# Class products in float32 column groups, key products by quarters, and first query panels in the probability buffers of a one-layer vision-transformer kernel

## The chip, the cores and the metric

The kernel runs on the 8 cores of one Trainium2 chip. Each core handles 4 of the 32 images; the cores exchange nothing. The metric is the device time of the slowest core in microseconds (us). Each core has a matrix engine (PE, with its weight loads shown apart as PEld), a vector engine (DVE), a scalar engine (ACT), GpSimd (POOL) and an engine that here only issues DMA transfers (SP).

## The reference

```
h = tok(log_dt, Lambda, x, 1024)              # 32 images x 128 tokens x 1024
h = concat([cls_tok repeated, h], axis=1)     # 129 tokens per image
h = h + attn(layernorm(h), wq, wk, wv, wo)    # 32 query heads, 8 key heads of 32
h = h + ffn(layernorm(h), bases, alphas)      # W_q = sum_k alphas_k * bases_k, 1024 x 1024

# in attn, s = 129 positions, all inside the first 128 or the last 128 of any query:
q, k = q*cos + rotate_half(q)*sin, k*cos + rotate_half(k)*sin
attn = softmax(where(allowed, q @ k.T / sqrt(32), NEG))
out = (attn @ v) @ wo.T
```

`tok` is a state-space kernel: for each of 128 token rows, the real part of a sum over 64 modes of a weight times a power series in 1024 positions. The class token is the same for all images, so its value and key rows are computed once per core.

## The kernel before

**Prelude.** `prelude` builds the token rows in 16 steps (`STEPS`) of 8 rows for 4 images. In a step POOL (L416, L417) and DVE (L676, L677, L680) make factors, PE multiplies them (L718), ACT copies the product out of the accumulator (L493, `evicted`), and SP stores it to DRAM as `x_tok` (L336). Four steps make a quarter, 128 rows. SP reads a quarter back in row order (`load_quarter`, L99) so that its rows can be normalised. The first two quarters (with the class row, tiles `t` = 0, 1, 2 in the code) are normalised on ACT inside the steps: sum (L507), squares (L515), POOL's power (L404), scaling (L524). PE then transposes them (L737) and ACT and DVE split the result into a rounded high part `th` (L487) and a remainder `tl` (L663). The tables `START`, `SQUARE`, `NORM`, `TURN_AFTER`, `SPLIT_AFTER`, `STORE_AFTER`, `ROWS_AFTER` say after which step each piece is put; every engine executes its own list strictly in the written order. In the gaps PE also builds the feed-forward weights (L698), which SP stores as `wf` (L313).

**Transformer.** `schedule` returns one list of steps; each engine goes through this list and executes its own share of each step, in this order. The steps that matter here are:

- `ns`, `n`: statistics (DVE L1177 to L1182, POOL power L1043) and normalisation (DVE L1194) of tiles 2 and 3, the last two quarters; `x`: their transposes (PE L1352) with the high (ACT L1115) and low split (DVE L1251).
- `cv`, `ck`: value and key product of the class row; `cvt`, `ckt`: turning them into columns. Before, PE multiplies the class column, broadcast to 128 columns, in three passes (high by high, high by low, low by high) over 8 blocks of 128, 24 products of 256 columns (`three`, L1318).
- `kp`, `k`: the key product of a block of 128 key columns; `kp` covers the first two quarters of the rows (24 products of 256 columns), `k` the last two.
- `q`: query product of 128 query columns with all 512 rows (24 products of 512 columns), followed by the rotary step on DVE (L1204, L1205) and POOL (L1091, L1094); `v`: the value product of an image.
- `split`, `low`: high (ACT L1111) and low part (DVE L1237 or POOL L1053) of a weight panel of 1 MB. The panels are: 0 values, 1 keys, 2 to 5 queries, 6 to 9 output, 10 to 13 feed-forward. They are loaded by SP in turn into two buffers, `stage0` and `stage1` (L1009), each load behind the low part of the panel that was there before.
- `sc`, `ex`, `t`, `pv` and others: the attention in eight units; `sc` of the first unit (PE L1412) waits until the rotary step of the fourth query product is done.

Panels 0 and 1 are loaded and split (ACT L533) in the prelude; DVE makes the low part of panel 1 (L682) and POOL that of panel 0 (L422) at the end of the prelude. The operands of `three` are float32 numbers rounded to the matrix engine's single-pass format (the profile prints all as f32); products of unrounded float32 operands appear as two passes each, with twice as many records.

## Time and profile before

| | |
|---|---|
| median of 3 runs | 319.73 us (319.47 to 321.24) |
| the profiled execution | 321.19 us, span of its slowest core 319.3 us |
| PE busy | 265.7 us, 83% of the span |
| DVE busy | 206.8 us, 65% |
| ACT busy | 163.5 us, 51% |
| POOL busy | 153.9 us, 48% |
| chain of work that ended last | PE 65%, DVE 9%, POOL 9%, ACT 6% |

The span runs from the first to the last instruction on the slowest core; the execution's own time has 1.9 us around it. Matrix products are pipelined, so the records of a run of products overlap: the pace of a run is its length divided by the number of products, not the mean duration of one. A granted clock of 1.00 means 2.4 GHz, 0.50 means 1.2 GHz, and a value between is a mean over a stretch in which both occurred.

### The profile page before, as it was taken

What the parts mean: (1) busy time and instruction counts of PE and PEld (TensorE: products, weight loads), DVE (VectorE), ACT (ScalarE), POOL (GpSimd) and SP (SyncE); (2) the same over time, 40 slices, a digit from 0 to 9 for tenths busy, and PEclk for the clock granted to TensorE, in tenths of its full rate; (3) what the DMA queues carried; (4) which work ended last, traced back from release to release, by engine and by line L of the source; (5) the groups of instructions that cost most, each with busy time, mean ns of one, the idle gap of its engine ahead of it and who ended that gap; (6) DMA issues with size and microseconds to landing.
All of it is one profiled execution on the core that took longest, in us unless ns stands there. A gap on an engine that the chain in (4) does not pass through costs nothing.

```text
span 319.3 us, 7669 instructions; the slowest of 8 cores (314.6 to 319.3 us)
## 1 busy us (share of the span) xinstructions
PE 265.7 (83%) x3084; PEld 239.1 (75%) x3084; DVE 206.8 (65%) x373; ACT 163.5 (51%) x446; POOL 153.9 (48%) x127
## 2 busy tenths in 40 slices
PE   0086439586499999999998599999999989999996
PEld 0086438475499988997877278877987879999996
DVE  0999978779846744376959966896897754421111
ACT  2899816187616040047868758877987624210000
POOL 3568999979920475831596772100010336660000
PEclk9999557789989999999999869999999999999999
DMA  4958999565474484302133023000000030511111
GB/s 115 373 129 297 338 293 305 160 221 150 110 191 161 134 260 134 133 0 68 67 131 133 14 118 134 2 2 0 3 1 2 2 131 2 181 38 49 35 49 51
DMA packets 17203, 37.66 MB, mean 118 GB/s; under 512 B 9840, under 2 KB 12432, under 8 KB 13840
## 3 DMA queue, kind: packets, MB, share of 16 engines
q1 hardware_dynamic: 15872, 28.76, 30.0%
q0 software_dynamic: 1152, 8.39, 7.3%
q8 instruction: 25, 0.41, 0.6%
q14 instruction: 10, 0.08, 0.1%
q10 hardware_dynamic: 144, 0.02, 0.1%
HBM read 24.57 MB, written 8.40 MB: 103 GB/s over the span
## 4 chain that ended last, share of the span: by engine, by line
PE 65%; DVE 9%; POOL 9%; ACT 6%; issue 5%; DMA 5%; ACTq 0%; DVEq 0%; POOLq 0%; SPq 0%
PE pI L1318 34%; PE pS L1318 16%; PE pT L1423 4%; PE pO L1440 2%; PE pS L1412 2%; DMA logdt<-in_log_dt 2%; POOL work L416 2%; POOL after_queries L1053 2%; POOL C L385 1%; ACT pr L1139 1%; DMA wfs<-x_tok 1%; PE pI L1352 1%; POOL work L417 1%; DMA x_tok<-xk 1%; PE pW L718 1%
## 5 line engine op out<-in xcount | busy, mean ns | idle before, releaser
L1139 ACT ACTIVATE pr<-pr,top 128x128 f32<-128x128 f32 x128 | 49.5, 393 | 22.7 <-DVE top L1264 22.7
L1318 PE MATMUL pI<-w,th 128*128 128x256 f32 x208 | 39.2, 288 | 1.3 <-DVE x L1303 1.2
L698 PE MATMUL pW<-pick,base 128*128 128x32 bf16 x768 | 21.3, 183 | 22.4 <-POOL pick L367 17.3
L698 PEld LDWEIGHTS pW<-pick,base 128*128 128x128 bf16 x768 | 20.6, 101 | 23.0 <-POOL pick L367 17.4
L1303 DVE TENSOR_TENSOR x<-pI,x 128x256 f32<-128x256 f32 x37 | 15.6, 421 | 32.5 <-PE pI L1318 32.5
L718 PE MATMUL pW<-work 128*64 128x64 f32 x512 | 21.8, 249 | 16.6 <-DVE work L680 8.1
L1318 PEld LDWEIGHTS pI<-w,th 128*128 128x128 f32 x208 | 32.2, 191 | 2.5 <-DVE x L1303 1.5
L718 PEld LDWEIGHTS pW<-work 128*64 128x64 f32 x512 | 19.9, 161 | 18.2 <-issue 13.2
L1091 POOL TENSOR_TENSOR rs<-rs,rope 128x512 f32<-128x512 f32 x9 | 15.5, 1721 | 30.7 <-DVE rs L1205 19.2
L1318 PE MATMUL pI<-w,tl 128*128 128x256 f32 x104 | 29.4, 282 | 0.0
L1151 ACT ACTIVATE pt<-pT 128x512 f32<-128x512 f32 x32 | 18.9, 590 | 20.2 <-PE pT L1423 16.4
L1318 PE MATMUL pI<-wh,th 128*128 128x256 f32 x96 | 29.2, 304 | 0.0
L1318 PE MATMUL pI<-wh,tl 128*128 128x256 f32 x96 | 27.8, 290 | 0.0
L1318 PE MATMUL pI<-wl,th 128*128 128x256 f32 x96 | 27.8, 290 | 0.0
L1080 POOL COPY last_tokens<-rec 128x512 f32<-128x512 f32 x8 | 6.8, 853 | 38.2 <-DVE rec L1272 38.2
L1139 ACT ACTIVATION_READ_ACCUMULATOR pr<-pr,top 128x1 f32 x128 | 24.5, 192 | 0.0
L1260 DVE TENSOR_TENSOR pr<-pS,mask 128x512 f32<-128x512 f32 x32 | 21.6, 674 | 2.0 <-PE pS L1412 2.0
L1264 DVE TENSOR_REDUCE top<-pr 128x4 f32<-128x516 f32 x32 | 22.1, 691 | 1.1
L1318 PEld LDWEIGHTS pI<-wh,th 128*128 128x128 f32 x96 | 19.1, 199 | 4.2 <-issue 4.2
L1423 PE MATMUL pT<-ident,pr 128*128 128x128 f32 x128 | 20.1, 281 | 2.6 <-ACT pt L1151 2.4
L1318 PE MATMUL pI<-th,w 128*128 128x512 f32 x64 | 20.8, 396 | 0.0
L1318 PEld LDWEIGHTS pI<-w,tl 128*128 128x128 f32 x104 | 19.8, 191 | 0.0
(245 smaller groups left out, 775.1 us busy)
## 6 DMA issues: line engine op xcount, KB each, us to landing
stage<-in_panels SPq DMA_DIRECT2D x10, 1024.0 KB, 7.1
base<-in_bases POOLq DMA_DIRECT2D x8, 1024.0 KB, 9.9
wf<-wfs SPq DMA_DIRECT2D x4, 1024.0 KB, 7.4
stage<-wf SPq DMA_DIRECT2D x4, 1024.0 KB, 5.6
x<-x_tok SPq DMA_DIRECT2D x4, 512.0 KB, 11.7
out_tokens<-x SPq DMA_DIRECT2D x16, 128.0 KB, 1.9
x_tok<-xk SPq DMA_DIRECT2D x10, 128.0 KB, 4.4
wfs<-x_tok SPq DMA_DIRECT2D x2, 512.0 KB, 4.3
```

Of the source, the lines that this page charges most:

```text
L416: G_.tensor_tensor(b_view(B2[i % DEEP]), *b_product(C2, D2, i), ALU.mult).then_inc(b2_ready, 1)
L698: last = nc.tensor.matmul(pW[n % 2 if n < LATE else 1][:, i, OB * b:OB * (b + 1)], base[n % NBASE][:, b, P * i:P * (i + 1)], pick[:, NPART ...
L718: last = nc.tensor.matmul(pK[i % 2][64 * r:64 * r + NB * NA, q * NBT:(q + 1) * NBT], G[u][:, h * NB * NA:(h + 1) * NB * NA], b[u][:, h * N ...
L1080: nc.gpsimd.tensor_copy(recb.rearrange("p (m j d) -> p m j d", m=4, j=4), rec[u % 2][:].rearrange("p (j m) -> p m j", m=4).unsqueeze(3) .b ...
L1091: nc.gpsimd.tensor_tensor(both(rs[r % 2][:]), both(rs[r % 2][:]), sin, ALU.mult).then_inc(sin_done, 1)
L1139: last = nc.scalar.activation(v, v, ACT.Exp, scale=-1.0, bias=top[par][:, 4 * j + m:4 * j + m + 1], accum_out=sums[par][:, 4 * j + m:4 * j ...
L1151: nc.scalar.activation(pt[j][:], pT[:], ACT.Copy).then_inc(pt_copied, 1)
L1260: V_.tensor_tensor(v, four(pS[j]), mask[:].unsqueeze(1).broadcast_to([P, 4, T]), ALU.add).then_inc(masked, 1)
L1264: V_.tensor_reduce(tops(top[par], j), with_zero(pr[par], j), AX.X, ALU.min).then_inc(top_ready, 1)
L1303: V_.tensor_tensor(res, bank[:, 0:PW], res, ALU.add).then_inc(item_taken, 1)
L1318: last = nc.tensor.matmul(out, lhs(a, i), rhs(b, i), start=(i == blocks.start and k == 0), stop=(i == blocks.stop - 1 and k == 2))
L1423: last = nc.tensor.transpose(pT[:, m * T:(m + 1) * T], pr[u % 2][:, c:c + T], ident[:])
```

## The change

- The class row is no longer split into high and low parts; its transposed column is copied as one float32 column (`c32`). `cv` and `ck` become 8 products each in unrounded float32, straight from the loaded panel: the 8 blocks go in turn to four groups of 32 output rows, so that four partial sums lie side by side in the accumulator. ACT copies them out (into `pt2`), and `cvt` and `ckt` become products with a constant column of 1/32 (`share`) that add the four groups; for `cvt` another product makes the broadcast value row.
- The key product is cut into four quarters per block instead of two halves: 8 steps of 24 products with 128 columns each.
- In the list, `cv`, `ck` and the key products of the first two quarters come first, the statistics of tile 3 come behind `cvt` and `ckt`.
- Panels 2 and 3 are loaded into the (still unused) probability buffers `pr0`, `pr1`. The low part of panel 0 moves from POOL at the end of the prelude to DVE behind the second query product; panel 4 is loaded into `stage0` behind it.
- In the prelude, tiles 1 and 2 get row buffers of their own, the second quarter is read back after step 8 instead of 9, the last `wf` store of the prelude goes after step 9 instead of 6, tiles 1 and 2 are scaled one step later, and DVE makes the low rows of tile 1 before the low part of panel 1.

The core of the diff:

```diff
-    SQUARE, NORM, RSTD = 1, 2, 5
+    SQUARE, NORM, RSTD = 1, (2, 3, 3), 5
     TURN_AFTER = (8, 11, STEPS - 1)
     HIGH_AFTER = (8, 12, STEPS - 1)
-    LOW_AFTER = 11
     after = lambda i, lag: [t for t, first in enumerate(START) if min(first + lag, STEPS - 1) == i]
     before = lambda i, lag: [t for t, first in enumerate(START) if min(first + lag, STEPS) == i]
     PANEL_AFTER = (0, 1)
-    SPLIT_AFTER = (9, 5)
+    SPLIT_AFTER = (10, 5)
     CHUNK_AFTER = {2: LATE, 5: LATE + 1}
-    STORE_AFTER = {1: 2, 6: 3}
-    ROWS_AFTER = {4: 0, 9: 1, 12: 2}
+    STORE_AFTER = {1: 2, 9: 3}
+    ROWS_AFTER = {4: 0, 8: 1, 12: 2}
...
-        rows = [mem["xn"][0]] + [wfs[t % 2][:].rearrange("p i n -> p (i n)")[:, 0:D] for t in range(2)]
+        rows = [mem["xn"][0]] + [sb(f"rows{t}", [P, D]) for t in range(2)]
...
-                    sp.wait_ge(wf_stored[q % 2], 32)
...
-            pool.wait_ge(mem["split_high"], 2)
-            pool.wait_ge(key_low, 1)
-            G_.tensor_tensor(mem["w0"][:, 1].rearrange("p i n -> p (i n)"), mem["stage"][0][:],
-                             mem["w0"][:, 0].rearrange("p i n -> p (i n)").bitcast(F32),
-                             ALU.subtract).then_inc(mem["split_low"], 2)
...
+                    if t == 0:
+                        nc.scalar.activation(mem["c32"][:, 4 * half:4 * half + 4],
+                                             pX[half][:, 0:4 * CW].rearrange("p (i c) -> p i c", i=4)[:, :, 0],
+                                             ACT.Copy).then_inc(high_ready, 1)
+                        continue
...
+            low_parts(1)
             dve.wait_ge(mem["split_high"], 1)
             V.tensor_tensor(mem["w1"][:, 1].rearrange("p i n -> p (i n)"), mem["stage"][1][:],
                             mem["w1"][:, 0].rearrange("p i n -> p (i n)").bitcast(F32),
                             ALU.subtract).then_inc(key_low, 1)
-            low_parts(1)
...
-    s = [("ns", 2), ("n", 2), ("ns", 3), ("ck",), ("kp", 0), ("n", 3)] + x(2) + [("kp", 1)] + x(3) + [("split", 2)]
-    s += [("cv",), ("ckt",), ("cvt",), ("low", 2), ("k", 0), ("split", 3), ("k", 1), ("q", 0), ("low", 3), ("q", 1)]
+    s = [("cv",), ("ck",), ("kp", 0, 0), ("kp", 0, 1), ("ns", 2), ("kp", 1, 0), ("kp", 1, 1)]
+    s += [("n", 2)] + x(2) + [("kp", 2, 0), ("kp", 2, 1), ("split", 2), ("cvt",), ("ckt",), ("ns", 3), ("low", 2), ("n", 3)] + x(3)
+    s += [("k", 0), ("split", 3), ("k", 1), ("q", 0), ("low", 3), ("q", 1), ("low", 0)]
...
+        stage_of = lambda n: pr[n - K_PANEL - 1][:, 0:IC * PW] if n in (K_PANEL + 1, K_PANEL + 2) else stage[n % 2][:]
...
+                if n == K_PANEL + 1:
+
+                    for k in range(2):
+                        sp.wait_ge(mem["wf_stored"][k], 32)
+                elif n == K_PANEL + 3:
+                    sp.wait_ge(value_low, 1)
+                    sp.wait_ge(class_ready, 1)
+                elif n == K_PANEL + 4:
+                    sp.wait_ge(mem["key_panel_low"], 1)
+                    sp.wait_ge(class_ready, 2)
+                elif n > K_PANEL + 4:
+                    sp.wait_ge(split_low, n - 3)
                 need(sp, sum_ready, min(n - 2, F_PANEL - 1) - O_PANEL + 1)
                 src = io["panels"][n] if n < F_PANEL else io["wf"][n - F_PANEL].rearrange("p i n -> p (i n)")
-                sp.dma_start(stage[n % 2][:], src).then_inc(panel_loaded[n % 2], 16)
+                sp.dma_start(stage_of(n), src).then_inc(panel_loaded[n % 2], 16)
...
+                    if panel == V_PANEL:
+
+                        dve.wait_ge(split_high, 2)
+                        V_.tensor_tensor(wl[0].rearrange("p i n -> p (i n)"), stage[0][:],
+                                         wh[0].rearrange("p i n -> p (i n)").bitcast(F32), ALU.subtract).then_inc(value_low, 1)
+                        continue
...
-            def key_part(block, quarters):
+            def key_part(block, quarter):
                 W = (wh[place_of(K_PANEL)], wl[place_of(K_PANEL)])
-                out = item_banks[BANK["k", block]][:].rearrange("p (b q h) -> p b q h", b=NB, q=4)[:, :, quarters, :]
-                rows = [t[:].rearrange("p i (b q h) -> p i b q h", b=NB, q=4)[:, :, :, quarters, :] for t in X]
+                out = item_banks[BANK["k", block]][:].rearrange("p (b q h) -> p b q h", b=NB, q=4)[:, :, quarter, :]
+                rows = [t[:].rearrange("p i (b q h) -> p i b q h", b=NB, q=4)[:, :, :, quarter, :] for t in X]
...
+                        last = nc.tensor.matmul(bank[:, 2 * kb:2 * kb + 2], row[:, P * kb:P * (kb + 1)],
+                                                mem["share"][:].broadcast_to([P, 2]), start=True, stop=True)
+                    if kind == "cvt":
+                        last = nc.tensor.matmul(bank[:, KVW:2 * KVW], mem["share"][:].broadcast_to([P, P]), row[:],
+                                                start=True, stop=True)
...
+                    raw = V_PANEL if kind == "cv" else K_PANEL
+                    bank = item_banks[6 + raw]
+                    pe.wait_ge(mem["class_column_ready"], 2)
+                    pe.wait_ge(panel_loaded[raw], 16)
+                    for i in range(IC):
+                        rows = slice(CW * (i % 4), CW * (i % 4) + CW)
+                        last = nc.tensor.matmul(bank[rows, 0:KVW], mem["c32"][:, i:i + 1].broadcast_to([P, CW]),
+                                                stage[raw][:, PW * i:PW * (i + 1)], start=(i < 4), stop=(i >= 4))
+                    last.then_inc(class_ready, 1)
```

DVE around tile 3, before: two statistics and the class copies (`pI` and `pS` are accumulator banks). The rows begin with the normalisation of tile 2.

```order
L1194 TENSOR_SCALAR xn<-xn,mv,rstd 128x1024
L1177 BN_STATS stats<-xn 128x6 x2
L1181 BN_AGGR mv<-stats 128x2
L1182 TENSOR_SCALAR mv<-mv 128x1
L1281 COPY last_tokens<-pI 128x256
L1194 TENSOR_SCALAR xn<-xn,mv,rstd 128x1024
L1251 TENSOR_TENSOR tl<-pS,th 128x16x32 x2
```

DVE at the same place, after (`pt` holds the class rows, `wl<-pr,wh` is the low part of panel 2):

```order
L1219 TENSOR_SCALAR xn<-xn,mv,rstd 128x1024
L1280 TENSOR_TENSOR tl<-pI,th 128x16x32
L1280 TENSOR_TENSOR tl<-pS,th 128x16x32
L1313 COPY pt<-pT 128x256
L1314 COPY vcol<-pT 128x2
L1317 COPY ctop<-vcol 128x64
L1311 TENSOR_SCALAR kcls<-pO 128x2
L1202 BN_STATS stats<-xn 128x6 x2
L1206 BN_AGGR mv<-stats 128x2
L1207 TENSOR_SCALAR mv<-mv 128x1
L1266 TENSOR_TENSOR wl<-pr,wh 128x2048
L1219 TENSOR_SCALAR xn<-xn,mv,rstd 128x1024
```

The statistics of tile 3 stood ahead of the low rows of tile 2; they now stand behind the four class copies, and the low part of panel 2 has come between them and the normalisation of tile 3.

PE at the entry of the transformer, after (`pT<-stage,c` and `pO<-stage,c` are the class products, `pS<-th,w` and `pS<-tl,w` the key products); before, this place held 24 products `pI<-w,ch` or `pI<-w,cl` of 128x256 and then key products of 128x4x64:

```order
L735 MATMUL pW<-ident,rows 128x128 x8
L1337 UNCONDITIONAL_BRANCH
L1440 MATMUL pT<-stage,c 32x256 x8
L1440 MATMUL pO<-stage,c 32x256 x8
L1345 MATMUL pS<-th,w 128x4x32
L1345 MATMUL pS<-tl,w 128x4x32
```

Both class products and four key steps now stand ahead of the transposes of tile 2.

SP from the last prelude load on, before and then after (`stage`, `pr` and `x` are the targets):

```order
L99 DMA xn<-x_tok 96x1024
L1001 UNCONDITIONAL_BRANCH
L99 DMA xn<-x_tok 32x1024
L1009 DMA stage<-in_panels 128x2048 x3
L1012 DMA x<-x_tok 128x1024 x4
L1009 DMA stage<-in_panels 128x2048 x5
```

```order
L99 DMA xn<-x_tok 96x1024
L1007 UNCONDITIONAL_BRANCH
L99 DMA xn<-x_tok 32x1024
L1026 DMA pr<-in_panels 128x2048 x2
L1026 DMA stage<-in_panels 128x2048
L1029 DMA x<-x_tok 128x1024 x4
L1026 DMA stage<-in_panels 128x2048 x5
```

The order of the loads is the same; panels 2 and 3 go to `pr`, and panel 4, the single `stage` load, now waits for the low part of panel 0 on DVE.

## Rows read from the trace of the kernel before

**Rows 1.** Windows: us, busy us by engine, granted clock (PEclk), DMA share, GB/s.

```profile
86.00:90.00 4.00, 3.79 (x19) 3.79 (x20) 2.30 (x6) 1.90 (x5) 3.73 (x4) 0.57 0.29 66
90.00:100.00 10.00, 10.00 (x88) 10.00 (x87) 5.43 (x11) 2.33 (x5) 0.55 (x1) 1.00 0.86 262
```

**Rows 2.** Chain that ended last, by time: start us, us, what.

```profile
84.92 1.25 ACT wfs L524
...
88.06 3.60 PE pI L1318 x24
91.66 2.88 PE pS L1318 x24
...
98.28 0.87 PE pI L1352 x8
99.15 2.82 PE pS L1318 x24
...
102.98 5.75 PE pS L1318 x48
108.72 5.47 PE pI L1318 x24
...
136.26 1.10 PE pS L1412 x32
...
195.74 0.99 PE pO L1440 x8
```

**Rows 3.** Timeline of ACT, POOL, DVE, PE: start, us, instruction, [idle before, releaser].

```profile
77.64 1.06 ACT L507 ACTIVATE D1a<-wfs 128x1024 f32<-128x1024 f32 x1 [0.72 <-DMA wfs<-x_tok]
...
80.09 1.06 POOL L417 TENSOR_TENSOR work<-U,phase 128x512 f32<-128x512 f32 x1
81.89 2.67 POOL L404 TENSOR_TENSOR p_rstd<-p_var,minus_half 128x1 f32<-128x1 f32 x1 [0.74 <-ACT p_var L518]
...
81.86 2.28 DVE L682 TENSOR_TENSOR w<-stage,w 128x2048 fp32r<-128x2048 f32 x1
...
86.21 1.84 PE L737 MATMUL pW<-ident,wfs 128*128 128x128 f32 x8 [2.83 <-ACT wfs L524]
```

**Rows 4.** Weight loads (PEld) by form in three windows: busy us, mean ns.

```profile
L1318 PEld LDWEIGHTS pS<-after_queries,ch 128*32 128x32 f32 x16 | 1.4, 109 | 0.0
...
L718 PEld LDWEIGHTS pW<-work 128*64 128x64 f32 x128 | 4.2, 138 | 3.5 <-DVE work L677 2.0 <-issue 1.5
...
L1318 PEld LDWEIGHTS pS<-th,w 128*128 128x128 f32 x32 | 5.0, 191 | 0.0
```

**Rows 5.** Timeline of PEld and PE: short products behind wide loads, then narrow loads.

```profile
68.79 0.57 PEld L737 LDWEIGHTS pW<-ident,xn 32*128 32x128 f32 x8
...
283.19 0.29 PE L1318 MATMUL pS<-after_queries,ch 128*32 128x128 f32 x2
...
284.45 0.28 PE L1318 MATMUL pS<-after_queries,ch 128*32 128x128 f32 x2
```

**Rows 6.** Timeline of DVE and POOL: tile 3, then POOL's last rotary addition ahead of `sc`.

```profile
94.35 1.29 DVE L1177 BATCH_NORM_STATS2 stats<-xn 128x6 f32<-128x512 f32 x2 [3.55 <-DMA xn<-x_tok]
...
96.74 0.81 DVE L1194 TENSOR_SCALAR xn<-xn,mv,rstd 128x1024 f32<-128x1024 f32 x1 [0.32 <-POOL rstd L1043]
...
99.38 1.29 DVE L1251 TENSOR_TENSOR tl<-pI,th 128x512 fp32r<-128x512 f32 x2 [0.63 <-ACT th L1115]
...
96.15 0.55 POOL L1043 TENSOR_TENSOR rstd<-mv,minus_half 128x1 f32<-128x1 f32 x1 [6.20 <-DVE mv L1182]
...
133.35 1.29 POOL L1094 TENSOR_TENSOR QT<-QT,rs 128x512 f32<-128x512 f32 x1
```

**Rows 7.** Timeline of SP, ACT and DVE: load of panel 4, its split, a low part.

```profile
105.63 0.33 SPq L1009 DMA_DIRECT2D stage<-in_panels  x1
...
112.94 1.92 ACT L1111 ACTIVATE w<-stage 128x2048 fp32r<-128x2048 f32 x1 [9.50 <-DMA stage<-in_panels]
...
103.32 2.28 DVE L1237 TENSOR_TENSOR wl<-stage,wh 128x2048 fp32r<-128x2048 f32 x1
```

More of the change, by code:

```diff
@@ L357, in _ @@
             G_.memset(mem["minus_half"][:], -0.5).then_inc(half_ready, 1)
+            G_.memset(mem["share"][:], 1.0 / CW).then_inc(mem["share_ready"], 1)
             for c in range(NBASE):
@@ L518, in _ @@
                     nc.scalar.activation(var[r], squares[r], ACT.Identity, bias=signs[r, 10:11]).then_inc(var_ready, 1)
-                for t in after(i, NORM):
+                for t in (t for t, first in enumerate(START) if first + NORM[t] == i):
                     r = tile_rows(t)
@@ L730, in _ @@
                     for half in range(2):
-                        need(pe, low_ready, 2 * (t - 1) + half + 1)
+                        if t == 1:
+                            pe.wait_ge(high_ready, half + 1)
+                        elif t == 2:
+                            pe.wait_ge(low_ready, half + 1)
                         r = tile_rows(t)
@@ L754 @@
 STATS = {"ns": "n", "ms": "m"}
-ITEMS = ("x", "cv", "cvt", "ck", "ckt", "v", "k", "q", "o", "oc", "y", "f", "fc")
+ITEMS = ("x", "cvt", "ckt", "v", "k", "q", "o", "oc", "y", "f", "fc")
 def schedule():
@@ L844, in banks_of @@
                 continue
+            if step[0] in ("cvt", "ckt"):
+                bank[step], before[step] = (6 if step[0] == "cvt" else 7), None
+                continue
             turn = (turn + 1) % (2 if i in attention else 4)
@@ L1044, in _ @@
                                             ALU.pow).then_inc(rstd_ready, 1)
+                if step == ("low", K_PANEL + 2):
+                    pool.wait_ge(split_low, 2)
+                    for k in range(XK):
+                        pool.wait_ge(mem["tok_stored"][k], 16 * len(range(k, STEPS, XK)))
+                    pool.wait_ge(mem["rows_turned"], 6)
+                    for t in pr:
+                        nc.gpsimd.memset(t[:].rearrange("p (n k) -> p n k", k=TZ)[:, :, T:TZ], 0.0).then_inc(zeros_ready, 1)
                 if kind == "low" and step[1] not in VECTOR_SPLITS:
@@ L1223, in _ @@
                 if kind in STATS:
-                    statistics(step)
                     if step == ("ns", 2):
                         mem["low_of_last_rows"]()
+                    statistics(step)
                 elif kind in ("n", "m"):
@@ L1368, in item @@
                 elif kind == "k":
-                    last = key_part(step[1], KEY_PARTS[1])
+                    pe.wait_ge(item_taken, ITEM["x", 3, 1] + 1)
+                    last = key_part(step[1], 3)
                 elif kind == "q":
```

78 lines of the change are left out of this document (38 added, 40 removed).

## The prediction

> **What bounds the kernel now.** I read the table of windows first, to see where PE is the bound; then the chain of waits in order of time, for what stands there; then the timelines of the other engines around its gaps; last the weight loads by form, because the change alters the shape of products. From 90 to 100 us PE and its weight loads are busy all the time at the full clock, while from 86 to 90 the granted clock is a mean of 0.57, both levels mixed [rows 1]. From 88.06 us on, the chain is PE alone, without a break, through class products, key products, transposes and queries up to the first scores at 136.26 [rows 2]. Ahead of that, PE sat idle for 2.83 us (83.38 to 86.21) until ACT had scaled the last prelude rows, and those transposes then took 1.84 us where the same eight take 0.87 at the full clock [rows 2, 3]. So two things are worth time here: what makes that tail late, and PE's own work between 86 and 136. Everything behind the first scores hangs on that moment and is the same in both kernels, so I work out the change of the start of the queries (108.72) and of the scores (136.26).
>
> **The change, part by part.**
>
> *Tail of the prelude.* ACT waited 0.72 us at 77.64 for the rows that now are read back a step earlier and without a 1 MB store ahead of them, so the row sums start 0.7 us earlier and the variance is there at about 81.2 instead of 81.89. POOL's power then took 2.67 us, beside DVE's low part of panel 1 (81.86, 2.28 us), where the same operation takes 0.55 elsewhere [rows 3, 6]. DVE now makes the low rows of tile 1 first, so the power runs alone, from 81.2 (POOL's last product ends at 81.15) to 81.7. ACT's scaling ended 1.6 us behind it (84.56 to 86.17) [rows 2, 3], so the rows are ready at 83.3, and PE's last prelude product ends at 83.38. The transposes start at 83.4 instead of 86.21: 2.8 us won, and it can't be more, since PE's own products end there; if the read comes as late as before, 2.1. With no idle time ahead of it PE keeps the full clock: 0.87 instead of 1.84. They end at 84.3.
>
> *Class products.* Removed: 3.60 and 2.82 us [rows 2]. Added: 8 products of 256 columns in four column groups. The nearest row has 4 products with 32 weight columns and 512 columns each, in four groups: 8 records in 0.99 us [rows 2]. Twice as many of half the length: 1.0 us each, PE at 86.3. The four groups running one after another would make it 4 us each; that row shows them side by side. The rest of the class work, 8 short passes at the pace of a weight load (0.12, below) and two of 256 columns at 0.25, is 1.45 us; before, 1.0 lay between the end of `cv` (101.97) and the last key products (102.98).
>
> *Key products by quarters.* Before: 96 products of 256 columns, 5.75 us for 48, 0.120 each [rows 2]. Now: 192 of 128 columns. If a product costs what its columns cost, nothing changes: 128 columns behind narrow loads of 32 weight columns ran at (284.45 - 283.19)/21 = 0.060 us [rows 5]. But each product loads its own 128 weight columns. Loads took 109, 138 and 191 ns for 32, 64 and 128 weight columns [rows 4]: a constant and 0.85 ns a column, so 109 ns of loading for 128 columns, which a product of 256 columns just covers and one of 128 doesn't. What happens when the load is longer than the product is seen in eight transposes of 32 columns behind loads of 128: the eight loads took 0.57 [rows 5], up to 0.07 each, where a quarter of a 128-column transpose (0.87/8 = 0.109, [rows 2]) would be 0.03; loads set the pace there. I take 0.120, the pace of the 256-column run. The bounds are 0.060 and 0.122, the load of 0.109 with the 0.013 by which the 256-column run exceeds 256 columns at 2.4 GHz. Then 24 products are 2.87 us, eight parts 23.0 us instead of 11.5. The first four run from 86.3 to 97.8. Their inputs are there: DVE came to the low part of panel 1 at 81.86; with low rows of 1.3 ahead of it and its own 2.28 it is done at 85.4 [rows 3, 6], and PE needs it at 86.3.
>
> The Trainium skill, "TensorE: Matmul & The Clock Gate", section on the back-to-back issue gap, gives about 81 ns per product for a stream of load and product pairs of 128 columns. By it eight parts would be 8 x 24 x 0.081 = 15.6 us, 7.4 less than mine. The same section's 131 ns at 512 columns isn't borne out here, where 24 such products took 5.47 us [rows 2].
>
> *Waits that appear on PE.* Each engine goes through the list in order. (a) The key products of the third quarter stand directly behind the transposes of tile 2 and need their low rows; from the start of such transposes to the end of the low rows is 2.4 us (98.28 to 100.67) [rows 2, 6], so they start at 100.2 and end at 105.95; before, other products covered this. The class columns follow until 107.4. (b) DVE reaches the statistics of tile 3 only behind `cvt` and `ckt`; their copies, four small operations, end at about 108.0, an estimate of 0.6 (none to 0.8, the price of a whole normalisation). From the statistics to POOL's power is 1.8 us (94.35 to 96.15) [rows 6]. DVE then begins the low part of panel 2, 2.28 us, while POOL makes the power beside it: 2.67 as in the row above, to 112.5; the normalisation, 0.81, ends at 113.4 [rows 3, 6]. PE, with only the transposes of tile 3 next in its list, stands from 107.4 to 113.4. (c) After 6 us idle I expect the lower clock, as after the 2.83 us: transposes 1.84, low rows 1.0 later than at the full clock, at 116.8. The last two key parts are 5.75, and I add 1.0 for the rest of the low clock (none, to 2.9 if it lasted through them): queries at 123.5, that is 14.8 us late. Before, DVE had done these statistics at 94 us and nothing waited.
>
> *Panels.* Panels 2 and 3 into the probability buffers: they may land earlier, but PE waited for no panel before, so nothing. The low part of panel 0 leaves POOL (nobody waited there) and goes behind the second query's rotary step on DVE, and SP's load of panel 4 waits for it, with the token loads and panel 5 queued behind. Say the second query ends at E (before: 119.66, now 134.4). Rotary 1.4 and low part 2.28: E + 3.7. Load to split 7.3 (105.63 to 112.94), split 1.92, low part 2.28 [rows 7]: E + 15.2. In DVE's list this stands ahead of the rotary step of the fourth query, from the end of whose product to POOL's last addition were 4.1 us (108.72 and four query products of 5.46, so 130.55, to 134.64) [rows 2, 6]: E + 19.4. PE reaches the scores at E + 16.6 (136.26 less 119.66). So the scores wait 2.8 us more; with a load alone in the queue 0.5 less, with one slowed by its followers 2 or 3 more.
>
> *At nothing:* the constant's memset, the copies of `c32`, later zeroing of the buffer edges, the later `wf` store (needed 100 us later).
>
> *Sum.* From 83.4 to the start of the queries PE spent 25.3 us before. By term: idle time of the tail -2.8, its clock -1.0, class products 2.0 for 6.4, -4.4, class columns +0.5, key products +11.5, tile 2's lows 2.4 for the transposes' 0.9, +1.5, the stand for tile 3 +6.0, tile 3's lows 3.4 for 0.9, +2.5, clock in the last key parts +1.0: 14.8. With 2.8 at the scores it is 17.6. The profiled execution, 321.19 us with a span of 319.3, becomes 338.8. It was 1.46 us above the median, so the median goes from 319.73 to 337.3.
>
> **Rivals.**
>
> *Columns set the pace.* If loads of 128 columns hide behind 128-column products, each part is 24 x 0.060 = 1.44, eight parts 11.4 less, and the waits stay: 337.3 - 11.4 = 325.9. For it: the pace of 0.060 and that loads are hidden at 256 columns; against: that row's loads were narrow.
>
> *Loads partly hidden*, half way at 0.090: eight parts 5.7 less, 331.6. The page's 81 ns named above would give 337.3 - 7.4 = 329.9; the trace of before has no product of this shape.
>
> *Faster: PE doesn't stand for tile 3.* The work of PE alone falls if columns set the pace. The place is the stretch from the class columns to the last key parts: my sum has 9.4 us there (107.4 to 116.8) and 1.0 of clock. With the fast pace the kernel is at 325.9, 6.2 above before, so if this stretch costs under 4.2 us it ends faster; with only the transposes' 0.9 left, at 316.4. It needs DVE's copies, statistics and POOL's power to run inside the key products. For it, only that POOL's power might slip ahead of DVE's low part; but that low part itself stands ahead of the normalisation, so this saves 0.4. Against it, the order in DVE's list.
>
> *It doesn't do what it says:* the tail stays as late as before (the read lands late or the power is stretched again). Then 2.8 and 1.0 are not won: 341.
>
> **How the numbers follow.** Loads set the pace: 0.70, with its own range 331 to 342 (clock 0 to 2.9 instead of 1.0, panel wait 0 to 5, tail lost). Columns: 0.14. Half way: 0.06. Faster: 0.07. Within 0.5%, a mixture of small errors in the fast cases: 0.03. Of what a measurement of this kernel can tell from no change, about 0.5% or 1.6 us, this makes faster 0.07, same 0.03, slower 0.90. The range has to take in most of the columns case: 325 to 342, which leaves out under 2 in 10.
>
> **What would show it.** Pace: the run of 128-column key products, 2.9 us for 24 or 1.4. Tail: transposes at 83.4, POOL's power at 0.55. Class products: 8 in 1.0 us. Tile 3: PE idle some 6 us ahead of its transposes, released by DVE's normalisation, and a low granted clock behind it. Panel 4: ACT waiting for its load behind the third query, scores later than E + 16.6. I am wrong if PE is busy through 107 to 117, or if the key parts run at the pace of their columns.

## The result, and the profile after

| | before | after |
|---|---|---|
| median of 10 runs | 319.92 us (319.37 to 321.3) | 346.8 us (345.76 to 348.44) |
| ratio to before, 95% interval | 1 | 1.0837 (1.0809 to 1.0864) |
| profiled execution, span of its slowest core | 321.19, 319.3 us | 346.82, 345.0 us |
| first query product starts | 108.72 us | 130.66 us |
| first scores start | 136.26 us | 163.20 us |

The changed kernel is 8.4% slower. 337.3 us had been predicted, with a range of 325 to 342: the side was right, and the time lies 4.8 us above the range. The scores came 26.9 us later than before instead of 17.6. Ratios here and below leave out the executions in which one die of the chip was slower at a lower granted clock; medians are over all executions.

The windows of the slowest core after (start and end; length; busy us of PE, PEld, DVE, ACT and POOL with instructions; granted clock; DMA share; GB/s) answer to [rows 1]:

```profile
86.00:90.00 4.00, 4.00 (x43) 3.56 (x35) 2.48 (x6) 0.61 (x2) 0.55 (x1) 1.00 0.85 217
90.00:100.00 10.00, 8.39 (x76) 8.15 (x74) 1.29 (x2) 2.01 (x3) 0.00 (x0) 1.00 0.54 177
100.00:110.00 10.00, 9.95 (x53) 9.98 (x54) 0.00 (x0) 0.87 (x1) 0.00 (x0) 0.59 0.01 2
110.00:120.00 10.00, 3.35 (x14) 2.68 (x13) 6.68 (x12) 1.88 (x3) 2.52 (x1) 0.50 0.00 1
120.00:130.00 10.00, 9.82 (x46) 9.85 (x47) 1.86 (x5) 1.11 (x1) 2.41 (x2) 0.50 0.00 0
130.00:140.00 10.00, 10.00 (x42) 8.29 (x42) 4.66 (x8) 0.00 (x0) 4.12 (x4) 0.87 0.01 2
```

Two things stand in them. PE has only 3.35 us of work between 110 and 120. And from 100 to beyond 130 us the granted clock is 0.59, 0.50, 0.50: PE runs at 1.2 GHz, although from 120 to 130 it is busy 9.82 of 10 us. By core, the eight show 0.50 to 0.66 from 100 to 109, and every one 0.50 from 109 to 130.

The chain of work that ended last (start, length, what) answers to [rows 2]:

```profile
81.07 1.79 PE pW L713 x32
82.86 1.90 PE pW L735 x8
84.76 1.01 PE pT L1440 x16
85.76 0.86 PE pO L1440 x16
86.63 10.87 PE pS L1345 x96
97.50 0.47 PE pI L1379 x4
...
100.06 8.87 PE pS L1345 x48
108.92 0.75 PE pT L1386 x4
...
116.71 1.11 PE pS L1379 x4
...
120.18 10.48 PE pS L1345 x48
130.66 6.49 PE pI L1345 x24
137.14 5.46 PE pS L1345 x24
...
158.66 4.54 PE pI L1345 x24
163.20 1.14 PE pS L1454 x32
```

The same work, 48 key products of 128 columns, appears at two paces: 96 of them take 10.87 us at the full clock, 0.113 each, and the last 48 take 10.48 us at the low one, 0.218 each. The 48 between (100.06) begin fast and end slow: in windows of 1 us the granted clock is 1.00 up to 101, 0.91 in the next, and 0.50 from 102 on.

The timelines of POOL, ACT, DVE and PE answer to [rows 3, 6] (start, length, engine, line, what, and in brackets the idle time before and its releaser):

```profile
79.98 0.56 POOL L402 TENSOR_TENSOR p_rstd<-p_var,minus_half 128x1 f32<-128x1 f32 x1
...
113.28 2.52 POOL L1055 TENSOR_TENSOR rstd<-mv,minus_half 128x1 f32<-128x1 f32 x1 [24.85 <-DVE mv L1207]
...
80.89 1.24 ACT L521 ACTIVATE rows<-rows,p_bias,p_rstd 128x1024 f32<-128x1024 f32 x1
...
113.12 2.28 DVE L1266 TENSOR_TENSOR wl<-pr,wh 128x2048 fp32r<-128x2048 f32 x1
...
100.06 0.30 PE L1345 MATMUL pS<-th,w 128*128 128x128 f32 x1 [1.66 <-DVE tl L1280]
...
116.71 1.11 PE L1379 MATMUL pS<-ident,xn 128*128 128x128 f32 x4 [5.33 <-DVE xn L1219]
```

The tail of the prelude is cured: POOL's power takes 0.56 instead of 2.67 us and ACT's scaling ends at 82.13. The two stands of PE are there as forecast, 1.66 us for the low rows of tile 2 and 5.33 for the normalisation of tile 3, behind which the power takes 2.52.

The weight loads by form, in the windows from 86 to 97 and from 120 to 130, answer to [rows 4]:

```profile
L1345 PEld LDWEIGHTS pS<-th,w 128*128 128x128 f32 x63 | 9.6, 192 | 0.4 <-issue 0.4
...
L1345 PEld LDWEIGHTS pS<-th,w 128*128 128x128 f32 x31 | 8.5, 332 | 1.9 <-issue 1.9
```

A load of 128 weight columns still takes 192 ns at the full clock, and 332 at the low one.

### The profile page after: what moved, and what is told of

The parts are those of the page before. It is cut to its first block, busy times and chain, and to the rows that moved or that the text cites. A ratio compares the mean times of both kernels' runs of the same rounds, so it can differ in the third digit from the quotient of the medians.

```text
span 345.0 us, 7847 instructions; the slowest of 8 cores (339.3 to 345.0 us)
## 1 busy us (share of the span) xinstructions
PE 285.1 (83%) x3170; PEld 256.9 (74%) x3170; DVE 208.1 (60%) x371; ACT 164.3 (48%) x448; POOL 149.5 (43%) x127
## 4 chain that ended last, share of the span: by engine, by line
PE 63%; DVE 12%; POOL 10%; issue 6%; DMA 4%; ACT 4%; DVEq 0%; ACTq 0%; POOLq 0%
PE pI L1345 29%; PE pS L1345 17%; PE pT L1465 4%; PE pW L713 3%; PE pS L1454 2%; POOL work L414 2%; PE pO L1482 2%; DMA stage<-in_panels 2%; POOL work L415 2%; DMA logdt<-in_log_dt 2%; PE pW L693 2%; POOL after_queries L1072 1%; POOL C L383 1%; ACT pr L1162 1%; PE pI L1379 1%
## 5 line engine op out<-in xcount | busy, mean ns | idle before, releaser
L1345 PE MATMUL pI<-w,th 128*128 128x256 f32 x208 | 40.7, 295 | 3.6 <-DVE rs L1230 2.3
L1345 PEld LDWEIGHTS pI<-w,th 128*128 128x128 f32 x208 | 33.3, 197 | 5.0 <-DVE rs L1230 2.5
L713 PE MATMUL pW<-work 128*64 128x64 f32 x512 | 22.8, 258 | 14.8 <-DVE work L675 9.0
L713 PEld LDWEIGHTS pW<-work 128*64 128x64 f32 x512 | 20.9, 170 | 16.3 <-issue 11.1
L1345 PE MATMUL pS<-th,w 128*128 128x128 f32 x128 | 30.0, 335 | 3.2 <-DVE tl L1280 3.2
L1345 PE MATMUL pI<-w,tl 128*128 128x256 f32 x104 | 30.1, 289 | 0.0
L1345 PEld LDWEIGHTS pS<-th,w 128*128 128x128 f32 x128 | 26.1, 250 | 4.2 <-issue 4.2
L1055 POOL TENSOR_TENSOR rstd<-mv,minus_half 128x1 f32<-128x1 f32 (+1 forms) x7 | 5.8, 832 | 52.4 <-DVE mv L1207 52.4
L1130 ACT ACTIVATE w<-stage 128x2048 fp32r<-128x2048 f32 x5 | 9.5, 1909 | 33.4 <-DMA stage<-in_panels 32.0
```

Of the source, the lines that this page charges most:

```text
L713: last = nc.tensor.matmul(pK[i % 2][64 * r:64 * r + NB * NA, q * NBT:(q + 1) * NBT], G[u][:, h * NB * NA:(h + 1) * NB * NA], b[u][:, h * N ...
L1130: nc.scalar.activation(wh[place_of(n)].rearrange("p i n -> p (i n)"), stage_of(n), ACT.Copy).then_inc(split_high, 1)
L1345: last = nc.tensor.matmul(out, lhs(a, i), rhs(b, i), start=(i == blocks.start and k == 0), stop=(i == blocks.stop - 1 and k == 2))
```

## Experiments

The theory was: the loads of 128 weight columns set the pace of the narrow key products (0.11 us instead of their columns' 0.06); a wait of PE ahead of such a run lets the clock fall, and a run of this kind doesn't bring it back; the stand for tile 3 and the late load of panel 4 come on top. The rival for the clock: the narrow products let it fall by themselves, without any wait. A ratio is always to the kernel before on the same chip.

**Key products in halves again, all else as changed.**

```diff
-    s = [("cv",), ("ck",), ("kp", 0, 0), ("kp", 0, 1), ("ns", 2), ("kp", 1, 0), ("kp", 1, 1)]
-    s += [("n", 2)] + x(2) + [("kp", 2, 0), ("kp", 2, 1), ("split", 2), ("cvt",), ("ckt",), ("ns", 3), ("low", 2), ("n", 3)] + x(3)
+    s = [("cv",), ("ck",), ("ns", 2), ("kp", 1, 0), ("kp", 1, 1)]
+    s += [("n", 2)] + x(2) + [("split", 2), ("cvt",), ("ckt",), ("ns", 3), ("low", 2), ("n", 3)] + x(3)
```

> The changed kernel with the key product in halves of 256 columns again (two parts where four stood, at the place of the second quarter and of the last), everything else as changed. Theory: the quarters cost twice, by weight loads that no longer hide behind the products (0.113 us for 128 columns, against 0.120 for 256) and by the matrix clock, which their sparse stream doesn't bring back (0.50 from 102 to 131 us). Then four parts and their low clock go: the queries start near 111 instead of 131 us, and the time falls by 17 to 20 us, to 327 to 330. Rival: the quarters cost only the pace, and the low clock comes from PE standing idle for tile 3, which stays: then some 10 us are won, 336.

Measured: 329.81 us, ratio 1.0224 (1.0063 to 1.0384). The chain:

```profile
88.56 5.98 PE pS L1346 x48
...
106.23 8.68 PE pS L1346 x48
```

Undoing the narrow products alone gives back about three quarters of the loss (the interval allows half to nine tenths). The first 48 products of 256 columns take 5.98 us, near the 5.75 of the kernel before. The stand for tile 3 is still there (6.13 us, for DVE's normalisation), and the clock still falls with it. But the last run, which starts at 1.2 GHz like the changed kernel's, takes 8.68 us instead of 10.48 for twice as many columns: under products of 256 columns the clock comes back on the way (0.50 from 106 to 109, 0.83 from 109 to 119).

**Quarters alone, put into the kernel before.** Each half of a key product is cut into two quarters at its old place, so the changed kernel's waits don't come with it.

```diff
-                    last = key_part(step[1], KEY_PARTS[1])
+                    for quarter in range(2, 4):
+                        last = key_part(step[1], quarter)
...
-                    key_part(step[1], KEY_PARTS[0])
+                    for quarter in range(2):
+                        key_part(step[1], quarter)
```

> The kernel before with one part of the change alone: each key product of 256 columns becomes two of 128, at the same places, so PE has no new wait. If the pace of loads is all, 192 products of 0.113 instead of 96 of 0.120 add 10 us: 330. If a stream of such products also lets the matrix clock fall with no idle time ahead of it, the key parts run at 0.213 in part and up to 20 us are added: 335 to 340, with a granted clock under 1 between 95 and 115 us.

Measured: 328.85 us, ratio 1.0194 (1.0001 to 1.0387). The chain, and then the windows of the slowest core:

```profile
89.91 5.31 PE pS L1318 x48
...
96.11 5.31 PE pS L1318 x48
...
106.09 10.67 PE pS L1318 x96
```

```profile
100.00:109.00 9.00, 8.61 (x77) 8.40 (x77) 4.33 (x7) 4.69 (x4) 0.00 (x0) 1.00 0.01 3
109.00:119.00 10.00, 10.00 (x81) 9.60 (x81) 3.67 (x8) 2.12 (x2) 2.80 (x3) 1.00 0.83 213
```

The pace is 0.111 us a product, and it is this pace alone that costs here: the clock is 1.00 from 97 to 119 on all eight cores. So the rival falls: a stream of narrow products that is bound by its weight loads held the full clock, even behind the one short wait in it, 0.39 us for the class copies ahead of the last 96. The scores start at 145.03 instead of 136.26, so the pace explains some 9 us of the 27; the rest needs the waits. The time alone would say less: its interval reaches down to 1.0001.

**Statistics of tile 3 early.** The stand for tile 3 goes; quarters stay.

```diff
-    s += [("n", 2)] + x(2) + [("kp", 2, 0), ("kp", 2, 1), ("split", 2), ("cvt",), ("ckt",), ("ns", 3), ("low", 2), ("n", 3)] + x(3)
+    s += [("n", 2), ("ns", 3), ("n", 3)] + x(2) + x(3) + [("kp", 2, 0), ("kp", 2, 1), ("split", 2), ("cvt",), ("ckt",), ("low", 2)]
```

> The changed kernel with the statistics and normalisation of tile 3 directly behind those of tile 2 in the list, and both tiles' transposes ahead of the third quarter; the class columns behind it. Theory of the stand: the 5.3 us before the transposes of tile 3 and the 1.5 us for its low rows go, about 7 us, to 340. If the low clock comes from that stand, the last two key parts run at 0.113 instead of 0.213 too and 5 us more go: 335. If it comes from the short wait for the low rows of tile 2 and the sparse products behind it, they stay at 0.213.

Measured: 333.17 us, ratio 1.0328 (1.0175 to 1.048). The windows of core 1 and of core 7, the slowest, in one and the same execution:

```profile
core 1: us, PE busy (x) PEld busy (x) DVE busy (x) ACT busy (x) POOL busy (x), PEclk, DMA share, GB/s
...
100.00:109.00 9.00, 9.00 (x79) 8.95 (x80) 3.50 (x7) 3.59 (x2) 0.00 (x0) 1.00 0.01 2
...
core 7: us, PE busy (x) PEld busy (x) DVE busy (x) ACT busy (x) POOL busy (x), PEclk, DMA share, GB/s
...
100.00:109.00 9.00, 9.00 (x46) 8.82 (x46) 0.88 (x5) 1.77 (x1) 0.00 (x0) 0.55 0.01 2
```

and PE's wait on core 7:

```profile
98.17 0.30 PE L1345 MATMUL pS<-th,w 128*128 128x128 f32 x1 [0.79 <-DVE tl L1280]
```

All eight cores wait 0.79 us here for the low rows of tile 3, behind eight transposes and ahead of the narrow products. On cores 0 and 7 the clock then falls and stays low until the queries (spans 330.6 and 331.7 us); on the other six it doesn't (320.1 to 325.5). The 48 products take 8.06 us on core 7 and 5.55 on core 1. The metric is the slowest core, so two cores of eight are enough for the whole price.

**Low part of the value panel early.** It moves on DVE to directly behind the low rows of tile 2, and the loads of panels 4 and 5 go with it.

```diff
-    s += [("n", 2)] + x(2) + [("kp", 2, 0), ("kp", 2, 1), ...
-    s += [("k", 0), ("split", 3), ("k", 1), ("q", 0), ("low", 3), ("q", 1), ("low", 0)]
+    s += [("n", 2)] + x(2) + [("low", 0), ("kp", 2, 0), ("kp", 2, 1), ...
+    s += [("k", 0), ("split", 3), ("k", 1), ("q", 0), ("low", 3), ("q", 1)]
```

> The changed kernel with the low part of the value panel behind the low rows of tile 2, where DVE stands idle, instead of behind the second query, so that panel 4 is loaded some 40 us earlier (its load also waits for the split of panel 2). If panel 4 sets the start of the scores, they come 16.6 us behind the end of the second query instead of 20.6, and the time falls by 4 us, to 343. If something else (the token loads, panel 5) takes its place, less than 1.

Measured: 344.45 us, ratio 1.0677 (1.0522 to 1.0833). The chain:

```profile
137.44 10.88 PE pS L1347 x48
...
159.51 1.10 PE pS L1456 x32
```

The second query ends at 137.44 + 5.44 = 142.9, and the scores start 16.6 us behind it, as in the kernel before; on the slowest core of the changed kernel they start 20.6 behind. So the late panel 4 cost 4.0 us there, not all of it by the load itself (see the smaller misses below). The ratios' intervals overlap, and the medians differ by 2.4 us.

**The short wait filled.** The version with early statistics, and in the place of its 0.79 us wait eight products of 512 columns whose results nobody reads.

```diff
-... + x(2) + x(3) + [("kp", 2, 0), ("kp", 2, 1), ...
+... + x(2) + x(3) + [("fill",), ("kp", 2, 0), ("kp", 2, 1), ...
...
+                elif kind == "fill":
+                    pe.wait_ge(class_copied, 2)
+                    wide = mem["w1"][:, 0].rearrange("p i n -> p (i n)")
+                    for i in range(8):
+                        nc.tensor.matmul(pO[:], wide[:, 0:P], wide[:, 0:4 * T], start=True, stop=True)
```

> The run with the statistics early (key products still in quarters; ratio 1.033) with 8 products of 512 columns, whose result is overwritten, between the transposes and the third quarter, where PE waited 1.5 us for the low rows. If that short wait lets the clock fall, it now stays at 1.00 and the third and fourth quarters run at 0.113 instead of 0.21: 10 us less, a ratio near 1.00. If the sparse products themselves let it fall, the clock falls as before and the ratio stays at 1.03.

Measured: 326.79 us, ratio 1.0253 (1.0161 to 1.0346). The chain of the slowest core:

```profile
98.45 1.86 PE pO L1428 x8
100.31 5.31 PE pS L1345 x48
...
106.89 5.42 PE pS L1345 x48
112.30 5.51 PE pI L1345 x24
```

No product waits, the clock is 1.00 from 100 to 120 on all eight cores, and both runs of 48 have the fast pace. The queries start 6.7 us earlier than on core 7 of the version without the fill, although 1.86 us of work were added. The ratios' intervals, 1.0175 to 1.048 and 1.0161 to 1.0346, overlap, and the ratio near 1.00 that was expected missed: the pace of the narrow products stays. Since six of the eight cores held the clock without the fill too, this run by itself is weak evidence that the wait is the cause; the next one is stronger. (The wait in question is the 0.79 us above, not the 1.5 of the expectation.)

**The longer wait of the changed kernel filled,** with six such products between the transposes of tile 2 and the third quarter, and nothing else changed:

```diff
-    s += [("n", 2)] + x(2) + [("kp", 2, 0), ("kp", 2, 1), ...
+    s += [("n", 2)] + x(2) + [("fill",), ("kp", 2, 0), ("kp", 2, 1), ...
```

> The changed kernel with the same six products of 512 columns between the transposes of tile 2 and the key products of the third quarter, where it waits 1.66 us for the low rows; nothing else. Theory (this wait lets the clock fall, and the products of 128 columns don't bring it back): the third quarter takes 5.3 us instead of 8.87 and the class columns run at the full clock; the stand for tile 3 comes some 3 us earlier, is still over 5 us, and behind it the last key parts are at the low clock again, about 10.5: queries about 3 us earlier, ratio about 1.073. Rival (the stream of 128-column products itself lets the clock fall): third quarter 8.9 again, ratio 1.084.

Measured: 342.78 us, ratio 1.0678 (1.0612 to 1.0744) against 1.0837 (1.0809 to 1.0864). The chain:

```profile
99.58 5.54 PE pS L1345 x48
...
115.49 10.48 PE pS L1345 x48
125.96 7.85 PE pI L1345 x24
```

The third quarter takes 5.54 us instead of 8.87, as the theory had it, and on all eight cores 5.54 or 5.55 instead of 8.84 to 10.43: the 1.66 us wait ahead of it, now 0.27, was what let the clock fall. The wait of 1.66 us also stands in two versions that moved only a low part (that of the value panel above, that of panel 2 below), and there too every core shows 0.50 from 102 to 106. From the first quarter to the queries the slowest core now needs 125.96 - 86.16 = 39.8 us instead of 130.66 - 86.63 = 44.0. The stand for tile 3 behind it (5.62 us) is untouched, the clock falls there, and the last quarter takes 10.48 as before. On these two cores 1.4 of the 4.2 us go again in the first query, which starts at the low clock and takes 7.85 us instead of 6.49; that query's time differs by core (6.44 to 7.63 in the changed kernel).

**The low part of panel 2 out of the power's way.** On DVE it goes behind the low rows of tile 3.

```diff
-... ("cvt",), ("ckt",), ("ns", 3), ("low", 2), ("n", 3)] + x(3)
+... ("cvt",), ("ckt",), ("ns", 3), ("n", 3)] + x(3) + [("low", 2)]
```

> The changed kernel with the low part of panel 2 (2.28 us on the vector engine) moved from between the statistics and the normalisation of tile 3 to behind the low rows of tile 3. Theory (GpSimd's power waits until the vector engine's subtraction of two operands is over, and the normalisation stands behind it): the power takes 0.55 us instead of 2.54, the matrix engine's stand for tile 3 is 3.3 us instead of 5.33, the clock still falls ahead of it, the queries start 2 us earlier; ratio about 1.077. Rival (the power is slow there for a reason of its own, the wait for its code for instance): power 2.5 again, ratio 1.083.

Measured: 344.43 us, ratio 1.0772 (1.0704 to 1.084). The timelines of POOL and PE:

```profile
113.20 0.55 POOL L1055 TENSOR_TENSOR rstd<-mv,minus_half 128x1 f32<-128x1 f32 x1 [25.45 <-DVE mv L1207]
...
114.65 1.12 PE L1379 MATMUL pS<-ident,xn 128*128 128x128 f32 x4 [3.35 <-DVE xn L1219]
```

The power takes 0.55 us, and the stand falls from 5.33 to 3.35 us: 1.98 of the 5.33 were this neighbour. The intervals of the ratios overlap, so the rows show this, not the times. The stand that is left is enough for the clock to stay low, 10.47 us for the last 48.

**Halves, early statistics and early value panel together.** The three edits above in one kernel.

```diff
-    s += [("n", 2)] + x(2) + [("kp", 2, 0), ("kp", 2, 1), ("split", 2), ("cvt",), ("ckt",), ("ns", 3), ("low", 2), ("n", 3)] + x(3)
-    s += [("k", 0), ("split", 3), ("k", 1), ("q", 0), ("low", 3), ("q", 1), ("low", 0)]
+    s += [("n", 2), ("ns", 3), ("n", 3)] + x(2) + x(3) + [("cvt",), ("ckt",), ("low", 0), ("split", 2), ("low", 2)]
+    s += [("k", 0), ("split", 3), ("k", 1), ("q", 0), ("low", 3), ("q", 1)]
```

> The changed kernel with all three costs taken out: key products in halves of 256 columns, tile 3's statistics and both tiles' transposes ahead, the value panel's low part behind the class columns. If the prediction's terms for the rest are right (tail 2.8 and its clock 1.0 won, class products 4.4 won, some 1 us of waiting for the low rows of tile 3), the queries start near 102 us instead of 108.7 and the kernel is 5 to 7 us faster than before, a ratio of 0.98. If the tail and the class products were covered by something else, the ratio is 1.00.

Measured: 316.69 us, ratio 0.9905 (0.9863 to 0.9947): faster than the kernel before by 1% (0.5 to 1.4), half of the 2% expected. The chain of the slowest core, 1:

```profile
88.04 5.09 DMA xn<-x_tok
...
99.19 8.48 PE pS L1348 x48
107.67 5.47 PE pI L1348 x24
```

With three losses gone the next one shows: the last 32 token rows arrive only at 93.1, PE waits for them ahead of the last transposes, and on this core the clock falls once more (0.51 from 100 to 105; the other seven stay at 1.00). Its queries start at 107.67; on the other seven they start at 98.0 to 103.6, where 102 was expected.

**The same without the changes in the prelude's tail.**

```diff
-    SQUARE, NORM, RSTD = 1, (2, 3, 3), 5
+    SQUARE, NORM, RSTD = 1, (2, 2, 2), 5
...
-    SPLIT_AFTER = (10, 5)
+    SPLIT_AFTER = (9, 5)
...
-    STORE_AFTER = {1: 2, 9: 3}
-    ROWS_AFTER = {4: 0, 8: 1, 12: 2}
+    STORE_AFTER = {1: 2, 6: 3}
+    ROWS_AFTER = {4: 0, 9: 1, 12: 2}
...
-            low_parts(1)
             dve.wait_ge(mem["split_high"], 1)
...
+            low_parts(1)
```

> The run with all three costs taken out, with the prelude's orders as in the kernel before (tables, and the low part of panel 1 ahead of tile 1's low rows). If the new orders win what was predicted for the tail, this is 2.8 to 3.8 us slower than that run. If something else ends at the same time, under 1 us.

Measured: 317.83 us, ratio 0.9955 (0.9925 to 0.9985). The chain:

```profile
80.06 2.58 POOL p_rstd L402
...
84.28 1.97 PE pW L735 x8
```

The stretched power and the slow transposes are back, as in [rows 2, 3], and yet it costs only 1.1 us in the medians (the intervals overlap), less than the 2.8 and 1.0 of the prediction. The chain of the slowest core of the version with the cured tail runs through the late token rows instead of the tail.

**Two attempts to get past that.** First, the load of panel 2 is issued only when the last token rows have landed. Second, the same with six filling products ahead of the class columns.

```diff
+                    sp.wait_ge(mem["rows_loaded"][1], 32)
```

> The version with halves, early statistics and early low part of the value panel (x5_all_three) waited on its slowest core until 93.1 us for the last 32 token rows, whose load ran beside the 1 MB loads of panels 2 and 3. Here the load of panel 2 is issued only when those rows have landed. Theory: the rows land about 2 to 3 us sooner, the key products of the last block start near 96.5 instead of 99.2, the panels are still early enough (panel 2 is split behind the queries' start only), ratio to before about 0.98 to 0.985. Rival: the load is slow by itself, or the panels now come late and ACT's split of panel 2 holds the first query: ratio as x5, 0.99, or above.

> x8_rows_first with six products of 512 columns behind the transposes of tile 3, whose results nobody reads; they keep the matrix engine busy where it would wait about 1 us for the low rows. Theory (the clock falls behind a short wait, and wide products come back slowly): granted clock 1.00 on every core from 86 us to the queries, the last key block 5.4 us instead of up to 8.5 on the cores where it fell; the fill itself costs 1.3 us of which most lies in the wait: ratio 0.003 to 0.007 below x8. Rival: with products of 256 columns the fall is rare enough, and the fill costs what it takes: ratio 0 to 0.004 above x8.

Measured: 317.48 us, ratio 0.9825 (0.9758 to 0.9891), and 317.55 us, ratio 0.9883 (0.985 to 0.9916). The chain of the first:

```profile
87.69 5.03 DMA xn<-x_tok
...
98.74 5.99 PE pS L1348 x48
```

The rows take 5.03 us without the panels of their own core beside them, against 5.09 with them, so those were not the cause (other cores' loads were not held back); that step of the expectation missed, and the interval overlaps that of the three edits together, so whether it gained anything stays open. In the first version the clock stayed at 1.00 from 86 to 100 on every core, although PE waited 1.63 and 2.12 us for the normalisation of tile 3 on cores 0 and 4, and the key products there were fast, so the fill had nothing to save; its ratio is 0.006 higher, again within the intervals. In both, all cores show a lower clock in the first queries (0.81 to 0.92 from 109 to 120), which the version with the three edits doesn't. It is no mean of 1.00 and 0.50: on core 0 of the first version every window of 1 us from 107 to 117 shows 0.81, so a steady value between the two does occur. What caused it wasn't tried.

## Why the prediction was wrong, step by step

**What held.** The direction and its three mechanisms. The tail: PE's last prelude transposes start at 82.86 instead of 86.21 (83.4 predicted), the power takes 0.56. These are one core's times: over the eight cores they start at 79.0 to 83.8, before at 82.9 to 86.7. The class products: 1.01 and 0.86 us (1.0 each predicted). The pace: loads set it, 0.113 us (0.120 taken, 0.122 the upper bound); the cases with 0.060 and 0.090 are refuted by the quarters put into the kernel before (0.111). The waits: 100.06 for the start of the third quarter (100.2 predicted), 5.33 us of stand for tile 3 (6.0), 3.47 for its transposes and low rows (3.4). The closeness of the 100.06 is in part luck: the prelude transposes took 1.0 us more than forecast, and against that PE came to them 0.5 us earlier and the 96 key products took 10.87 instead of 11.5.

The Trainium skill, "TensorE: Matmul & The Clock Gate", section "Back-to-back issue gap", gives about 81 ns for a stream of load and product pairs of 128 columns. This stream of rounded float32 products ran at 111 to 113 ns, so 81 is not borne out here, and the measurement decides.

The stretch of POOL's power that stood behind 2.0 us of that stand is shown, by the row of 0.55 us with DVE's subtraction out of the way. In the changed kernel the subtraction ends at 113.12 + 2.28 = 115.40 and the power at 113.28 + 2.52 = 115.80; in the kernel before it was 84.14 and 84.56 [rows 3]. The Trainium skill, "SBUF — State Buffer", section "SBUF: two separate sides", says that GpSimd and a VectorE operation with two inputs from SBUF take turns on a shared pair of ports, one blocking the other until it is done. The two ends, POOL's 0.40 and 0.42 us behind DVE's, agree with that.

**What failed.** The term "clock in the last key parts +1.0", whose bound was 2.9, and the full clock that the third quarter and the class columns were given without a term of their own. The low clock did last through the last key parts, and that cost 10.48 - 5.42 = 5.1 us (5.42 is the same 48 products at the full clock, with the short wait filled), not 1.0. The bound was wrong by its own condition too: 2.9 is half of the parts' 5.75, while half the clock makes a run twice as long. From the start of the third quarter on, slowest core:

| | predicted, us | measured, us |
|---|---|---|
| third quarter, 48 products | 5.75 | 8.87 |
| class columns (to the start of the stand) | 1.45 | 2.46 |
| stand for tile 3 | 6.0 | 5.33 |
| transposes and low rows of tile 3 | 3.4 | 3.47 |
| last quarter, 48 products, with the clock term | 6.75 | 10.48 |
| first and second query | 10.9 | 11.95 |
| second query's end to the scores | 19.4 | 20.6 |

The four rows in which the low clock is (third quarter, class columns, last quarter, queries) are 3.12 + 1.01 + 3.73 + 1.0 = 8.9 us too small; the stand and its low rows add -0.6, the panel's wait 1.2, and 0.1 was won ahead of the third quarter. That is the miss: the scores came 163.20 - (136.26 + 17.6) = 9.3 us later than forecast.

The wrong step in the reasoning was to take the recovery of the clock from the kernel before. There, after 2.83 us of idle time, the granted clock was back by 90 us [rows 1], and the work under which it came back were products of 256 columns. The prediction carried "to 2.9 if it lasted through them" over to products of 128 columns. The runs show the difference: behind the same kind of stand, 48 products of 256 columns took 8.68 us and the clock returned within them, while 48 of 128 columns ran at 1.2 GHz from the first to the last (10.48 us), and it came back only under the queries' products of 512 columns (0.87 from 130 to 140). And the prediction let the clock fall only behind the 6 us stand; the 1.66 us wait, which it had worked out itself, was priced at its length alone. The filled version shows that its price in the third quarter was 3.3 us more (8.87 - 5.54), and up to 4.9 on other cores.

Two smaller misses. The tail's clock: "with no idle time ahead of it PE keeps the full clock" held on five of the eight cores, but not on the slowest, where the transposes took 1.90 us. PE had waited 0.89 us ahead of its last prelude product there; since it waited as long on cores that kept the clock (0 and 7), what decided isn't shown. And the wait for panel 4 was 4.0 us on the slowest core instead of 2.8. Up to the end of its low part the working held (14.7 us behind the second query's end instead of 15.2), but the last to finish was not POOL's addition (161.34). It was a value product of PE that needs the accumulator of the fourth query and so stood behind its rotary step on DVE, in front of the scores:

```profile
158.66 0.50 PE L1345 MATMUL pI<-w,th 128*128 128x256 f32 x2 [2.32 <-DVE rs L1230]
```

Its 24 products took 4.54 us here and 3.13 or 3.14 on the other seven cores of the same execution. On this core the granted clock fell once more behind the wait of 2.32 us (0.50 from 160 to 163). So 1.4 of the 4.0 us are the clock again; on the other cores the scores come 17.0 to 19.4 us behind the second query's end, inside the forecast's E + 19.4.

**Where the 27 us went.** By the experiments, not added up exactly, since the parts share the clock: the pace of the narrow products by itself 1.9% (6 us of the median, 9 at the scores), their part with all that the clock made of it 6% (1.0837 to 1.0224), the late panel 4 us on the slowest core (1.4 of them the clock), and the stand for tile 3 5.3 us plus the low clock behind it. The class products give back 6.42 - 1.87 = 4.55 us; the tail starts PE's transposes 3.35 us earlier, and where it was undone the medians differ by 1.1.

## What to carry to other kernels

A product whose columns are fewer than its weight load needs was paid twice here: by the load's pace, and by a matrix clock that, once fallen, such a stream didn't bring back. So when an edit puts a short wait ahead of a run of narrow products, price the run at the low clock to its end, and price it so if only some cores may fall, since the slowest one is measured. Wide products put into the wait are a cheap test for it. And when a list moves one engine's statistics behind others' results, read what has come between the statistics and their use: here 2 of 5.3 us were one subtraction.

## What the runs showed of the hardware

- A stream of narrow products bound by weight loads (0.111 us each) held 2.4 GHz on all eight cores where PE hadn't waited for more than 0.39 us ahead of it; behind a wait of 1.66 us the clock fell on eight of eight cores, in each of three versions, behind 0.79 us on two of eight, and with the wait filled by products of 512 columns (0.27 us or nothing left of it) on none.
- At 1.2 GHz the same stream ran at 0.218 us a product, for 10.48 us without a break, and the clock stayed at 0.50 (on core 7 of the version with early statistics from 102 to 119, class columns between); products of 256 columns behind such a stand had it back within their 8.68 us.
- Ahead of products of 256 columns, waits of such lengths did not decide by themselves: in front of the changed kernel's value product 1.76, 2.00 and 2.54 us left the clock at 1.00 on three cores and 2.32 us was followed by a fall on a fourth; in front of tile 3, 1.63 and 2.12 us were followed by none, 1.53 us in another version by one. What decides is not shown.
- Float32 products of 32 weight columns and 256 columns in four column groups overlapped: 8 of them, 16 records, took 0.86 to 1.01 us, where 16 products of 256 columns one after another would take about 1.9 (an estimate, at the 0.120 us of the key products).
